# Graph attention on eight cores: a_heads spread by full-height matmuls from split rows, LayerNorm tensors left in PSUM, small steps moved between engines, new orders

**Profile.** The page is one execution under the profiler, slowest core; times in us unless marked ns, Lnnn a source line. Parts: engine busy times, 40 slices in busy tenths (PEclk is TensorE's granted clock), DMA queues, the critical chain, the costliest instruction groups (busy, mean ns, idle before and its releaser), DMA issues.

```text
span 134.9 us, 2631 instructions; the slowest of 8 cores (132.6 to 135.0 us)
## 1 busy us (share of the span) xinstructions
PE 120.8 (90%) x830; PEld 108.6 (81%) x830; DVE 110.4 (82%) x355; ACT 99.7 (74%) x234; POOL 82.2 (61%) x99
## 2 busy tenths in 40 slices
PE   6999999999999999999999989996999799858600
PEld 6534788888989999999999979996999799858500
DVE  6448939978988858999696978599989898999981
ACT  4351169999999999989999799976897448563310
POOL 5078962166098998284899782767461613756780
PEclk9999999999999999999999999999999999999975
DMA  4996986500200000000000000000000000102113
GB/s 130 146 262 204 302 208 153 156 5 2 78 0 0 5 0 2 0 7 0 0 0 2 5 0 0 0 0 0 5 0 0 2 5 0 39 0 78 39 39 117
DMA packets 3618, 6.71 MB, mean 50 GB/s; under 512 B 403, under 2 KB 1427, under 8 KB 3477
## 3 DMA queue, kind: packets, MB, share of 16 engines
q1 hardware_dynamic: 3604, 6.56, 18.1%
q10 hardware_dynamic: 2, 0.01, 0.0%
HBM read 5.52 MB, written 1.05 MB: 49 GB/s over the span
## 4 chain that ended last, share of the span: by engine, by line
PE 61%; DVE 18%; ACT 11%; issue 6%; POOL 1%; POOLq 0%; DVEq 0%; ACTq 0%
PE bank L405 37%; PE bank L478 6%; PE bank L413 5%; PE bank L452 4%; DVE raw_a L898 3%; PE bank L442 3%; PE bank L547 2%; ACT ht_hi L577 2%; DVE f2pad L903 2%; ACT raw_b L686 2%; ACT elu_w L647 2%; DVE raw_a L1008 2%; ACT att L629 2%; ACT pt_hi L577 1%; DVE raw_a L1000 1%
## 5 line engine op out<-in xcount | busy, mean ns | idle before, releaser
L345 POOL TENSOR_TENSOR ht_lo<-elu_w,ht_hi 128x512 fp32r<-128x512 f32 x15 | 19.4, 1294 | 10.1 <-ACT ht_hi L577 10.0
L331 POOL TENSOR_TENSOR att<-att,inv 128x512 f32<-128x512 f32 x16 | 16.6, 1042 | 12.0 <-DVE inv L868 12.0
L478 PE MATMUL bank<-wo_hi,ht_hi 128*128 128x256 f32 x64 | 18.4, 288 | 0.0
L405 PE MATMUL bank<-pt_hi,proj_hi 128*128 128x256 f32 x64 | 18.3, 286 | 0.0
L405 PE MATMUL bank<-pt_hi,proj_lo 128*128 128x256 f32 x64 | 18.1, 282 | 0.0
L405 PE MATMUL bank<-pt_lo,proj_hi 128*128 128x256 f32 x64 | 18.0, 282 | 0.0
L478 PE MATMUL bank<-wo_hi,ht_lo 128*128 128x256 f32 x64 | 17.9, 279 | 0.0
L478 PE MATMUL bank<-wo_lo,ht_hi 128*128 128x256 f32 x64 | 17.9, 279 | 0.0
L629 ACT ACTIVATE att<-att,negmax 128x256 f32<-128x256 f32 x32 | 16.0, 515 | 0.4 <-DVE negmax L860 0.4
L405 PE MATMUL bank<-wh_hi,xt_hi 128*128 128x512 f32 x32 | 13.9, 436 | 0.0
L577 ACT ACTIVATE proj_hi<-bank 128x512 fp32r<-128x512 f32 x16 | 9.5, 601 | 5.8 <-PE bank L405 5.7
(11 more groups left out here) (140 smaller groups left out, 400.2 us busy)
## 6 DMA issues: line engine op xcount, KB each, us to landing
x_buf<-in_x_t SPq DMA_DIRECT2D x4, 256.0 KB, 7.5
raw_a<-in_w_heads SPq DMA_DIRECT2D x4, 256.0 KB, 5.3
raw_b<-in_w_out SPq DMA_DIRECT2D x1, 1024.0 KB, 6.0
x_buf<-in_x_rows SPq DMA_DIRECT2D x4, 256.0 KB, 6.2
out_y<-raw_a SPq DMA_DIRECT2D x8, 128.0 KB, 1.9
raw_a<-in_w SPq DMA_DIRECT2D x1, 512.0 KB, 6.8
elu_w<-in_adj SPq DMA_DIRECT2D x1, 256.0 KB, 7.0
a_out_b<-in_a_out SPq DMA_DIRECT2D x1, 256.0 KB, 5.4
```

Source lines behind the costliest of these rows:

```text
L331: nc.gpsimd.tensor_tensor(att[:, s, :, :], att[:, s, :, :], inv[:, s, :].unsqueeze(2).broadcast_to([P, NC, N]), ALU.mult).then_inc(probs_d ...
L345: nc.gpsimd.tensor_tensor(flat(ht[1][:, s, :, :]), elu_w[:, (i - 1) % ELU_SLOTS, :], flat(ht[0][:, s, :, :]), ALU.subtract).then_inc(h_lo_ ...
L405: mm = nc.tensor.matmul(ps, lhs(a, i), rhs(b, i), start=(start and i == 0 and j == 0), stop=(last_stop and i == n - 1 and j == 2))
L478: mm = nc.tensor.matmul(ps[:, 0:O], ht[s][:, slot, oc, mc * P:(mc + 1) * P], wo[t][:, k, :], start=(k == 0 and j == 0), stop=(k == KC - 1 ...
```

**Timings so far.**

| | before |
|---|---|
| time, median of 3 runs | 136.72 us (136.68 to 136.96) |
| the profiled execution | 136.96 us, spans of the cores 132.6 to 135.0 us |
| TensorE matmul busy | 120.8 us (90%) |
| VectorE busy | 110.4 us (82%) |
| ScalarE busy | 99.7 us (74%) |
| GpSimd busy | 82.2 us (61%) |

**Task.**

```python
def _gat_heads(x, adj, W, a):            # x: [B,N,F], W: [H,F,O], a: [H,2O] -> [B,H,N,O]
    O = W.shape[-1]
    Wh = jnp.einsum('bnf,hfo->bhno', x, W)
    f1 = jnp.einsum('bhno,ho->bhn', Wh, a[:, :O])
    f2 = jnp.einsum('bhno,ho->bhn', Wh, a[:, O:])
    e = f1[:, :, :, None] + f2[:, :, None, :]
    e = jnp.where(e > 0, e, 0.01 * e)
    e = jnp.where(adj[None, None] > 0, e, -1e9)
    attn = jax.nn.softmax(e, axis=-1)
    return jnp.einsum('bhnm,bhmo->bhno', attn, Wh)

# x: (32, 256, 256), adj: (256, 256), W_heads: (4, 256, 256), a_heads: (4, 512), all else 256 wide
h = jax.nn.elu(_gat_heads(x, adj, W_heads, a_heads))
h = jnp.transpose(h, (0, 2, 1, 3)).reshape(B, N, -1)
out = jax.nn.elu(_gat_heads(h, adj, W_out[None], a_out[None])[:, 0])
ffn = jnp.maximum(out @ w1 + b1, 0.0) @ w2 + b2
y = ffn + out
y = layernorm(y) * ln_gamma + ln_beta
return layernorm(x + y)
```

**Modification.**

- a_heads is loaded as 16 rows (8 rows of 256, twice). ScalarE rounds them (a_hi), VectorE makes one row set that holds high and low parts (a_split), and TensorE broadcasts each row with a 128-row selector out of the identity, fp32r instead of fp32 with one row. The selector is built by VectorE in setup_dve.
- 18 warm-up matmuls in place of 14, and 6 more after the a rows (keep_warm).
- u's high part is made by ScalarE, its low part by GpSimd; both were VectorE's. masks goes from GpSimd to VectorE; bias_rows goes later on GpSimd, its load too; zeroing of L2, R2, b12r goes from VectorE to GpSimd. xt_lo(1) comes after u_lo.
- The doubling of the f2 columns goes from VectorE to ScalarE (f2_twins). f2_sp lies in its PSUM bank.
- The LayerNorm tensor stays in its PSUM bank until norm_out, which writes the rows to be stored; the bank stays held as long, and the wait for the earlier store moves to norm_out.
- The orders of all engines and the table BANK are new; they are left out below but for their starts.

```diff
-WARM_UP, WARM_UP_BANK = 14, 7
+WARM_UP, KEEP_WARM, WARM_UP_BANK = 18, 6, 7
...
-        a_heads_row = raw_b[0:1, :]
+        raw_a_heads = raw_b[0:2 * AROWS, 0:O]
+        a_sel = pt[0][:, 0:2, :, :].rearrange("p s c n -> p (s c n)").rearrange("p (r m) -> p r m", r=AROWS)
+        a_sp = pt[1][:, 0, 0, :]
+        a_hi_r = pt[1][0:2 * AROWS, 0, 1, :]
         u_terms = att[:, :, :, :].rearrange("p s c n -> p (s c) n")
+        b12_hi = rt[0][0:2, 1, :, :].rearrange("p c n -> p (c n)")
         raw_adj = elu_w[:, 0, :].bitcast(I32)
-        raw_b12 = elu_w[0:2, 1, :]
-        b12_hi = elu_w[0:2, 2, :].bitcast(F32R)
+        raw_b12 = raw_a[0:2, late:late + 2 * O]
...
-            sp.dma_start(raw_b12, b12.partition_broadcast(2)).then_inc(b12_loaded, 16)
             sp.wait_ge(a_ready, H)
...
             sp.wait_ge(u_done, 4)
+            sp.dma_start(raw_b12, b12.partition_broadcast(2)).then_inc(b12_loaded, 16)
...
+            nc.gpsimd.memset(b12r[:, :].bitcast(F32), 0.0).then_inc(pool_chain, 1)
+            for t in (L2, R2):
+                nc.gpsimd.memset(t[:, :, :].bitcast(F32), 0.0).then_inc(halves_zeroed, 1)
...
+            def u_lo():
+
+                pool.wait_ge(u_hi_done, 1)
+                hi, lo = (t[:, :, :].rearrange("p c (h r) -> p c h r", h=H)[:, :, :, 0:4].rearrange(
+                    "p c h (j e) -> p c h j e", e=2) for t in u_in)
+                for c in range(FC):
+                    for e in range(2):
+                        ins = nc.gpsimd.tensor_tensor(lo[:, c, :, :, e], u_sum[:, c, :, :], hi[:, c, :, :, e],
+                                                      ALU.subtract)
+                ins.then_inc(u_made, 1)
...
-            wheads_lo(1), wheads_lo(2), wheads_lo(3), xt_lo(1), masks(), bias_rows(), xt_lo(2), norm(0, 0), norm(0, 1)
+            wheads_lo(1), wheads_lo(2), wheads_lo(3), u_lo(), xt_lo(1), wout_lo(0), xt_lo(2), norm(0, 0), norm(0, 1)
...
             def a_rows(q):
 
                 ps = take("a", q)
-                pe.wait_ge(a_loaded, 16)
-                nc.tensor.matmul(ps[:, :], ones_r[0:1, 0:P].bitcast(F32), a_heads_row[:, 2 * q * O:2 * (q + 1) * O],
-                                 start=True, stop=True).then_inc(a_ready, 1)
+                pe.wait_ge(a_sp_done, 1)
+                for j in range(2):
+                    mm = nc.tensor.matmul(ps[:, j * O:(j + 1) * O], a_sel[:, 2 * q + j, :], a_sp, start=True, stop=True)
+                mm.then_inc(a_ready, 1)
+
+            def keep_warm():
+
+                for _ in range(KEEP_WARM):
+                    nc.tensor.matmul(bank[BANK["wh", 0, 0]][:, 0:N], ones_r[:, 0:P], ones_r[:, :], start=True, stop=True)
...
-            a_rows(0), a_rows(1), a_rows(2), a_rows(3), project(0, 0), project(0, 1), project(0, 2), f_rows(0)
+            a_rows(0), a_rows(1), a_rows(2), a_rows(3), keep_warm(), project(0, 0), project(0, 1), project(0, 2)
+            f_rows(0), project(0, 3), f_rows(1), project(1, 0), scores(0, 0), scores(0, 1), scores(0, 2)
...
-            act.dma_start(a_heads_row, a_heads.unsqueeze(0)).then_inc(a_loaded, 16)
+            a_rows_in = a_heads.rearrange("(r o) -> r o", r=AROWS)
+            for e in range(2):
+                act.dma_start(raw_a_heads[e * AROWS:(e + 1) * AROWS, :], a_rows_in).then_inc(a_loaded, 16)
...
+            def a_hi():
+                act.wait_ge(a_loaded, 32)
+                copy(a_hi_r, raw_a_heads).then_inc(a_hi_done, 1)
...
+            def u_hi():
+
+                act.wait_ge(u_done, 4)
+                hi = u_in[0][:, :, :].rearrange("p c (h r) -> p c h r", h=H)[:, :, :, 0:4].rearrange(
+                    "p c h (j e) -> p c h j e", e=2)
+                for c in range(FC):
+                    for e in range(2):
+                        ins = copy(hi[:, c, :, :, e], u_sum[:, c, :, :])
+                ins.then_inc(u_hi_done, 1)
...
+            def f2_twins(g, mc):
+
+                act.wait_ge(f2_sums_done, NC * g + mc + 1)
+                cols = f2pad[:, g % 2, mc, 0:FCOLS].rearrange("p (j e) -> p j e", e=2)
+                copy(cols[:, :, 1], cols[:, :, 0]).then_inc(f2_cols_done, 1)
...
             def norm_out(g, c):
                 act.wait_ge(shift2_done, NC * g + c + 1)
-                nc.scalar.activation(ln[:, g % 2, c, :], ln[:, g % 2, c, :], ACT.Identity, scale=rs2[:, g, c:c + 1],
+                if g == 0:
+                    act.wait_ge(w12_lo_done, 1)
+                if g >= 2:
+                    act.wait_ge(stored[g % 2][c], 16 * (g // 2))
+                nc.scalar.activation(ln[:, g % 2, c, :], bank[BANK["r", g, c]][:, 0:O], ACT.Identity, scale=rs2[:, g, c:c + 1],
                                      bias=shift2[:, g, c:c + 1]).then_inc(ln2_done, 1)
...
-            xt_hi(0), wheads_hi(0), wheads_hi(1), wheads_hi(2), wheads_hi(3), xt_hi(1), project_hi(0, 0)
+            xt_hi(0), a_hi(), wheads_hi(0), wheads_hi(1), wheads_hi(2), wheads_hi(3), u_hi(), project_hi(0, 0)
+            project_hi(0, 1), xt_hi(1), project_hi(0, 2), f_hi_(0), wout_hi(0), project_hi(0, 3), f_hi_(1), wout_hi(1)
...
             def setup_dve():
 
                 nc.vector.memset(ones_r[:, :].bitcast(F32), 1.0).then_inc(ones_made, 1)
-                for t in (L2, R2):
-                    nc.vector.memset(t[:, :, :].bitcast(F32), 0.0)
-                nc.vector.memset(b12r[:, :].bitcast(F32), 0.0)
+                nc.vector.memset(a_sp.bitcast(F32), 0.0)
                 for t in u_in:
                     link(nc.vector.memset(t[:, :, :].bitcast(F32), 0.0))
                 dve.wait_ge(consts_made, 1)
+                link(nc.vector.tensor_reduce(a_low[:, :], ident[:, AROWS:2 * AROWS], AX.X, ALU.add))
+                for e in range(2):
+                    r = slice(e * H, (e + 1) * H)
+                    link(nc.vector.scalar_tensor_tensor(
+                        out=a_sel[:, r, :], in0=ident[:, e * H:(e + 1) * H].unsqueeze(2).broadcast_to([P, H, P]),
+                        scalar=-1.0, in1=ident[:, AROWS + e * H:AROWS + (e + 1) * H].unsqueeze(2).broadcast_to([P, H, P]),
+                        op0=ALU.mult, op1=ALU.subtract))
                 nc.vector.tensor_reduce(row_h[:, :, :], row_sel[:, :, :, :], AX.X, ALU.add).then_inc(zeros_made, 1)
                 nc.vector.tensor_reduce(row_w[:, :], row_sel[:, :, :, :].rearrange("p k h e -> p k (h e)"), AX.X,
                                         ALU.add).then_inc(rows_made, 1)
+
+            def a_split():
+
+                dve.wait_ge(a_hi_done, 1)
+                nc.vector.scalar_tensor_tensor(out=a_sp[0:2 * AROWS, :], in0=a_hi_r, scalar=a_low[0:2 * AROWS, 0:1],
+                                               in1=raw_a_heads, op0=ALU.mult, op1=ALU.subtract).then_inc(a_sp_done, 1)
 
             def wheads_lo(k):
 
...
                             raw_wh[:, c, h * O:(h + 1) * O], 1.0, 0.0, ALU.mult, ALU.add, u_sum[:, c, h, j:j + 1])
                 ins.then_inc(u_done, 1)
 
-            def u_split():
-
-                dve.wait_ge(u_done, 4)
-                hi, lo = (t[:, :, :].rearrange("p c (h r) -> p c h r", h=H)[:, :, :, 0:4].rearrange(
-                    "p c h (j e) -> p c h j e", e=2) for t in u_in)
-                for c in range(FC):
-                    for e in range(2):
-                        ins = nc.vector.tensor_copy(hi[:, c, :, :, e], u_sum[:, c, :, :])
-                ins.then_inc(u_hi_done, 1)
-                dve.wait_ge(u_hi_done, 1)
-                for c in range(FC):
-                    for e in range(2):
-                        ins = nc.vector.tensor_tensor(lo[:, c, :, :, e], u_sum[:, c, :, :], hi[:, c, :, :, e],
-                                                      ALU.subtract)
-                ins.then_inc(u_made, 1)
+            def masks():
+                dve.wait_ge(adj_loaded, 16)
+                nc.vector.tensor_scalar(flat(mask[:, :, :]), raw_adj, 0.0, MASKED, ALU.is_le,
+                                        ALU.mult).then_inc(masks_made, 1)
...
-                    dve.wait_ge(f2_cols_done, n)
+                    dve.wait_ge(f2_sums_done, n)
                 if g >= 2 and mc == 0:
                     dve.wait_ge(f2_ready, g - 1)
                 cols = f2pad[:, g % 2, mc, 0:FCOLS].rearrange("p (j e) -> p j e", e=2)
...
                                                          a_out_b[:, j * O:(j + 1) * O], 1.0, 0.0, ALU.mult, ALU.add,
                                                          cols[:, j, 0:1])
                 ins.then_inc(f2_sums_done, 1)
-                dve.wait_ge(f2_sums_done, n + 1)
-                nc.vector.tensor_copy(cols[:, :, 1], cols[:, :, 0]).then_inc(f2_cols_done, 1)
...
             def f2_split(g):
                 dve.wait_ge(f2_hi_done, g + 1)
-                if g:
-                    dve.wait_ge(lr2_done, g)
-                nc.vector.scalar_tensor_tensor(out=f2_sp_t[:, :], in0=f2_hi_t[:, :], scalar=row_w[0:FCOLS, 2:3],
```

(82 more changed lines are left out.)

108 lines of the change are left out of this document (36 added, 72 removed), and 30 rows, old and new, of the table BANK.

**Effect.** Faster: a run takes 0.52% less time than it did.

The changed kernel took 136.01 and 136.19 us, against 136.72 us (136.68 to 136.96) before: a ratio of 0.9948, 95% interval 0.9927 to 0.997, so 0.5% or about 0.7 us faster. Three of its five timed executions (146.13 to 146.56 us) had a granted clock of 0.82 to 0.84 on two or four cores and are left out. The profiled execution took 136.19 us.

The account below looks back on a forecast made before the run. TensorE was taken to set the pace from about 24 to 110 us, so only the start and the VectorE-busy end could move; 0.4 + 0.3 + 0.5 + 0.3 = 1.5 us gave 135.2 us, range 133.2 to 137.4 us.

Parts of the forecast that it names:

- The start: From the broadcast of a_heads to the R factors of graph 0: forecast to gain 0.4 us and 0.3 us, together 0.7 us.
- the last term: LayerNorm, last in the sum: kept in PSUM with the same operations, it frees two waits on stores, 0.3 us.
- The first projection starts at about the same 8.4 us: Start: the new broadcast's matmuls are cheaper but wait for selector, two wide VectorE operations and split rows; no earlier projection start.
- With the clock kept up the projections end earlier: Start: projections end some 1.5 us earlier, mostly not passed on because f of graph 0 waits for u; 0.4 us gained.
- R beside a busy GpSimd: R factors at the start, 3.88 us for four operations: GpSimd now has other wide subtractions there, so only 0.3 us gained.
- The f2 doubling leaves VectorE: Middle and end: eight doublings (about 2 us) go to ScalarE at similar price without holding up VectorE's queue; 0.5 us gained.
- LayerNorm in PSUM frees two waits on stores: LayerNorm: operations and their number stay the same, two waits on stores are freed; 0.3 us gained.
- The strongest way to the other side: Selector and masks delay VectorE's u sums and first factors 1 to 2 us, TensorE's gap grows, ScalarE stops TensorE; 138.0 us.

**Why the prediction was right in direction and twice too large.**

**Main cause.** The changed kernel is 0.5% faster (136.01 and 136.19 us against 136.72 us) because two gains just outweigh two losses. The variants below ran later, beside the kernel before at 137.07 or 136.92 us, so their percentages compare ratios to it. The gains: the full-height broadcast with more warm-ups brings the first scores of the four late cores from 22.3 to 22.8 us down to 20.8 to 21.3 us (with the old broadcast put back and the 10 added warm-up matmuls taken out the kernel took 138.14 us, 1.3% more), and the stretch behind the first scores is 1.55 us shorter, 108.15 us for 109.7 us, which in the new orders hangs on the doubling of the f2 columns having left VectorE (put back, in a variant with the subtraction for W_out moved away from L, it took 134.89 us in place of 132.78 us). The losses: VectorE's L stands still behind GpSimd's subtraction for W_out, with TensorE idle and on three cores its clock down behind it (with that one subtraction moved the kernel took 132.78 us, 2.7% or 3.6 us less), and the last stores leave in a bunch (with two 128x1 steps moved it took 135.16 us, 0.9% less).

The sum on the slowest core, as first scores, stretch to VectorE's last step, and end: 21.1 + 111.3 + 2.6 = 135.0 us before (or 22.8 + 109.7 + 2.3 on a late core) and 20.9 + 109.7 + 3.8 = 134.4 us after. The start was forecast to gain 0.7 us and gained 0.2 us, the doubling of the f2 columns was forecast at 0.5 us and the stretch gained 1.6 us, and the LayerNorm in PSUM was forecast to gain 0.3 us while the end lost 1.2 us. So the forecast failed in the last term and in the start; that the sum kept its sign owes something to the stretch, which gained three times its term.

- **The first projection starts at about the same 8.4 us.** This was the wrong step at the start. It rested on one core. The chain of the profiled core had the a rows in 3.82 us; on four others the same eight took 7.19 us and the projections began at 11.71 us. After the change they begin at 8.6 to 9.7 us on all cores: up to 1.2 us later than the profiled core's 8.34 us, and 2 to 3 us earlier on those four. The slowest core gained, by a way that the forecast had not seen. The broadcast and its warm-ups alone in the old kernel still gained nothing (ratio 0.9994), as five cores then lost the clock behind the gap.
- **With the clock kept up the projections end earlier, but f of graph 0 waits for u, and the split of u costs as much on ScalarE and GpSimd; 0.4 us come of it.** The wait is right, the 0.4 us did not come on the profiled cores. The clock was 1.00 from 8 to 12 us where it had been 0.57, and the split took 0.51 and 0.69 us; f of graph 0 began at 14.41 us, before at 14.22 us. On the four late cores, which the forecast did not know of, it began 3.5 to 3.8 us earlier. What kept the clock was the warm-ups: with 10 of them taken out the first projections ran at 0.63 us each and the kernel lost 2.2 us.
- **R beside a busy GpSimd: 0.3 us.** The wait was seen, and taken as a small term. It is the largest one that a run has shown here. L and R together took 4.4 us before on the profiled core and take 3.9 us after, which is near the 0.3 us; but on the four late cores they had taken 1.8 us, GpSimd being idle there, and those lost 2.1 us. Moving one GpSimd subtraction was worth 3.6 us: on core 0, 2.05 us of start and 1.55 us of clock. The forecast should have priced it from the row itself: four R took 3.88 us where the next ones of the same shape take 0.41 us each.
- **The f2 doubling leaves VectorE: 0.5 us.** Direction right, size too small: putting it back cost 2.1 us, and the whole stretch gained 1.55 us. The eight copies took 3.3 us of VectorE before: one takes 0.17 us at the least, and one took 1.29 us. Another change frees VectorE in the same stretch, and the forecast had no term for it: the factors of the second layer read their split rows from SBUF before (the first two lines here) and read them from their PSUM bank after (the last two):

```profile
L923 DVE TENSOR_SCALAR L<-f_sp_t,row_w x4: 392/835/1373, 73.7 to 108.5; 4x256 fp32r<-4x256 f32 x4
L925 DVE TENSOR_SCALAR R<-f_sp_t,row_w x4: 395/396/1381, 75.0 to 108.8; 4x256 fp32r<-4x256 f32 x4
L970 DVE TENSOR_SCALAR L<-bank,row_w x4: 523/527/533, 70.7 to 106.5; 4x256 fp32r<-4x256 f32 x4
L972 DVE TENSOR_SCALAR R<-bank,row_w x4: 523/524/527, 71.1 to 107.0; 4x256 fp32r<-4x256 f32 x4
```

  (durations in ns, least, median, greatest). In all they took 6.0 us before and 4.2 us after. No run undid this or the new orders alone, so how the 1.55 us divide between them and the doubling stays open.
- **LayerNorm in PSUM frees two waits on stores: 0.3 us.** This step failed. There was nothing to free: in the kernel before, VectorE never stood idle before the eight scalings that carried those waits, on any core. VectorE's scaling stayed as long (0.47 us) and its final step grew from 0.41 to 0.54 us. Above all, in the new orders all of ScalarE's six rows come after its last feed-forward step, from 122.16 us on (before from 115.06 us), the last two behind late shifts. Four stores fell due between 129.0 and 130.6 us; the time behind VectorE's last step grew from 2.3 to 2.9 us to 3.4 to 4.4 us. That is the order and not the place in PSUM: with two shifts earlier and the tensor still in PSUM it was 2.3 to 2.5 us.
- **The strongest way to the other side: the first factors and the gap grow by 1 to 2 us, 138.0 us.** The gap did grow, from 0 to 1.9 us, on the four late cores, but by GpSimd's subtraction beside L and not by the selector and the masks (VectorE's sums for u began 0.4 and 0.6 us later on cores 0 and 3, and no later on a late one), and on cores that gained more than that by the broadcast. On the other four it had been between 0.3 and 2.4 us and became 1.9 us, and the kernel did not get slower.

**What to carry to other kernels.**

Read the same milestones (the first projection, the first scores, the last step) on every core before pricing a change at the start: the slowest core's chain hid both a broadcast that took twice as long on four others and a fall of the clock that only some cores had. An operation of 0.4 us that lasted 2.5 us in the trace was a collision with what another engine did at that time, and moving the other engine's step was worth more than any other change tried here. Before counting a wait as freed, look whether the engine ever stood in it. When work at the end is held back so that a buffer frees differently, look at how the last stores are spaced.

**What the runs showed of the hardware.**

- **VectorE and GpSimd on SBUF.** A 128x256 TENSOR_SCALAR from SBUF to SBUF took 0.41 us alone and 2.54 us beside a GpSimd TENSOR_TENSOR of 2.40 us that started with it, on all eight cores; a 128x2 copy took 0.17 us at the least and 1.09 us beside one of 1.30 us, and both ended with it. VectorE's operations that read PSUM did not stretch: beside GpSimd's xt_lo of 23.05 to 24.34 us the split of f took its usual 0.47 us and the masking 0.42 us; the factors of the second layer ranged from 0.39 to 1.38 us reading SBUF and from 0.52 to 0.53 us reading PSUM. The Trainium skill, SBUF — State Buffer, "SBUF: two separate sides", states that VectorE's two-port operations and GpSimd take the shared pair of ports as an exclusive lock for the whole instruction and that "the other fully blocks". By that rule L, if it is such a two-port operation, cannot go on until GpSimd's operation ends, and the trace agrees: 16.87 + 2.40 = 19.27 us for GpSimd, 19.41 us for L. It does not agree for every GpSimd operation: on core 3 of the kernel before, L took 0.41 us from 16.66 us on, in the middle of GpSimd's 2x512 TENSOR_SCALAR (1.57 us from 15.99 us on), and neither was longer than usual; the four R behind it then stretched beside two TENSOR_TENSORs.
- **TensorE's clock after a gap.** Behind the 1.9 us gap before the first scores, the clock was 1.00 on five cores and fell to 0.50 (1.2 GHz in place of 2.4 GHz) on three, for some 3 us; the projections then took 0.63 us in place of 0.40 us, and the core ended 1.55 us later. With no gap it fell on no core. The length of the gap alone does not tell the cores apart: 2.04 us before the first scores went with a fall on one core and with none on another, in the old kernel with the new broadcast. The windows of core 0 of the kernel after (start and end, length, busy us of TensorE, its weight loads, VectorE, ScalarE and GpSimd with their operations, granted clock, DMA share, GB/s):

```profile
21.00:22.00 1.00, 1.00 (x7) 0.99 (x7) 0.92 (x3) 0.70 (x2) 0.00 (x0) 0.72 0.89 229
22.00:23.00 1.00, 1.00 (x4) 0.72 (x3) 1.00 (x5) 1.00 (x3) 0.02 (x1) 0.50 0.59 221
23.00:24.00 1.00, 1.00 (x4) 0.81 (x3) 1.00 (x5) 1.00 (x3) 1.00 (x1) 0.50 0.19 74
24.00:25.00 1.00, 1.00 (x5) 0.87 (x5) 0.41 (x5) 1.00 (x5) 0.26 (x1) 0.57 0.00 0
```

  The Trainium skill, TensorE: Matmul & The Clock Gate, "What's actually happening", says that the throttled state is the default and that activity releases it; the runs agree, with 10 fewer warm-up matmuls costing 2.2 us and running the first projections at 0.63 us.
- **One-row matmuls.** Eight fp32 matmuls with one row took 3.8 to 4.1 us or 7.19 us, by core, and left the clock up on none: the first projections behind them took 0.63 us on every core of the kernel before. On the four cores with 7.19 us the granted clock in the windows read 1.00 all the time; the slow stretch showed only in the durations.
- **Stores.** With four stores of 128 KB falling due within 1.6 us, the median landing of the eight was 2.5 to 3.0 us by core and the end came 3.4 to 4.4 us behind VectorE's last step; with two of them 2.1 and 2.3 us earlier, 1.9 to 2.2 us and 2.3 to 2.5 us.
